# A new step order for a fused patch-embedding, attention and mixture-of-experts kernel, with paired PSUM banks from the sixth expert

**Trace summary.** How to read it: one execution, slowest core, us unless ns; L and a number is a source line. 1 busy time by engine, 2 the same in 40 slices (tenths; PEclk the granted TensorE clock), 3 DMA queues, 4 the chain that set the end, 5 groups by cost and what they waited for, 6 DMA issues and landing times.

```text
span 230.9 us, 5598 instructions
## 1 busy us (share of the span) xinstructions
PE 219.0 (95%) x2317; PEld 118.9 (51%) x2317; DVE 137.6 (60%) x387; ACT 100.8 (44%) x146; POOL 32.8 (14%) x55
## 2 busy tenths in 40 slices
PE   8799999999978989999999999999999999999992
PEld 7676797777647424443643533434343345333551
DVE  0870255684996797847596476456564374344483
ACT  2001332477143533456435556653655553554450
POOL 5050020300530200000200120302320000000323
PEclk9999999999999999999999999999999999999998
DMA  7999920000002999229990019994299930000022
GB/s 261 411 407 419 408 92 4 0 0 3 3 0 81 241 223 207 45 80 236 237 221 18 0 61 226 238 216 94 91 239 228 214 70 3 1 0 3 3 46 48
DMA packets 10378, 31.04 MB, mean 134 GB/s; under 512 B 5512, under 2 KB 6120, under 8 KB 8688
## 3 DMA queue, kind: packets, MB, share of 16 engines
q1 hardware_dynamic: 10284, 30.64, 48.2%
q10 hardware_dynamic: 68, 0.03, 0.1%
HBM read 29.28 MB, written 1.34 MB: 133 GB/s over the span
## 4 chain that ended last, share of the span: by engine, by line
PE 83%; DVE 6%; DMA 4%; issue 2%; ACT 2%; POOL 0%; POOLq 0%; SPq 0%; DVEq 0%; ACTq 0%
PE ps L535 24%; PE ps L547 22%; PE ps L369 12%; DMA big<-in_x 4%; PE ps L461 4%; PE ps L419 3%; PE ps L469 2%; PE ps L475 2%; PE ps L437 2%; PE ps L479 2%; PE ps L563 1%; ACT w1raw L755 1%; PE ps L584 1%; PE ps L512 1%; PE ps L446 1%
## 5 line engine op out<-in xcount | busy, mean ns | idle before, releaser
L755 ACT ACTIVATE w1raw<-ps 128x1024 f32<-128x1024 f32 (+1 forms) x65 | 65.6, 1010 | 51.4 <-PE ps L535 51.3
L535 PE MATMUL ps<-xg,w1r 64*64 64x512 f32 (+1 forms) x520 | 67.8, 592 | 1.3 <-ACT w1raw L755 1.3
L547 PE MATMUL ps<-w1raw,w2r 64*64 64x512 f32 (+1 forms) x520 | 66.4, 582 | 0.0
L1003 DVE TENSOR_TENSOR xg<-h,big 128x512 f32<-128x512 f32 x64 | 44.9, 715 | 26.5 <-PE ps L535 24.6
L547 PEld LDWEIGHTS ps<-w1raw,w2r 64*64 64x64 f32 x520 | 19.8, 132 | 32.7 <-issue 18.4
L535 PEld LDWEIGHTS ps<-xg,w1r 64*64 64x64 f32 x520 | 17.7, 132 | 29.6 <-issue 24.1
L369 PE MATMUL ps<-big,wf 64*64 64x256 f32 (+1 forms) x512 | 27.9, 371 | 1.7 <-DMA big<-in_x 1.7
L369 PEld LDWEIGHTS ps<-big,wf 64*64 64x64 f32 x512 | 21.4, 133 | 6.6 <-DMA big<-in_x 1.9
L1183 POOL TENSOR_TENSOR gwt<-st,mhalf 128x8 f32<-128x8 f32 x4 | 6.9, 1731 | 74.5 <-DVE st L944 74.5
L1190 POOL TENSOR_TENSOR st<-st,mhalf 128x8 f32<-128x8 f32 (+1 forms) x5 | 7.7, 1536 | 69.2 <-DVE st L1022 64.6
L461 PE MATMUL ps<-G,kvs 128*128 128x512 f32 (+3 forms) x48 | 14.0, 441 | 0.0
(11 more groups left out here) (235 smaller groups left out, 227.2 us busy)
## 6 DMA issues: line engine op xcount, KB each, us to landing
big<-gate_rows SPq DMA_DIRECT2D x8, 768.0 KB, 14.8
big<-in_x SPq DMA_DIRECT2D x2, 2304.0 KB, 14.9
big<-gate_rows SPq DMA_DIRECT2D x8, 512.0 KB, 9.8
big<-in_x SPq DMA_DIRECT2D x2, 1792.0 KB, 19.6
big<-gate_rows SPq DMA_DIRECT2D x8, 384.0 KB, 6.5
big<-gate_rows SPq DMA_DIRECT2D x16, 128.0 KB, 2.8
big<-gate_rows SPq DMA_DIRECT2D x8, 256.0 KB, 4.2
w1raw<-in_w SPq DMA_DIRECT2D x1, 1024.0 KB, 26.6
```

The lines of the kernel that those rows point to most:

```text
L535: last = mm(ps[cols, pair + g, t], w1r[rows, e, cols], xg[rows, n % 3, t], start=True, stop=True)
L547: last = mm(ps[D * g:D * g + D, BANK_Y + f, t], w2r[rows, e, :], hr[rows, n % 2, g, t], start=False, stop=e == NE - 1, skip_group_check=True)
L755: fn(hr[:, n % 2, :, t], ps[:, pair:pair + 2, t], ACT.Relu).then_inc(relu_ok, 1)
L1003: tt(xg[:, n % 3, :], h[:, k, :], gbs[:, k % 2, e, :], ALU.mult).then_inc(xg_ok, 1)
```

**Timings so far.**

- time, median of 3 runs: 234.17 us (232.86 to 234.29)
- the profiled execution's own time: 232.7 us
- its span: 230.9 us
- TensorE (PE) busy: 219.0 us, 95%
- VectorE (DVE) busy: 137.6 us, 60%
- ScalarE (ACT) busy: 100.8 us, 44%
- GpSimd (POOL) busy: 32.8 us, 14%
- mean granted clock of TensorE: 0.997
- TensorE busy, 0 to 10 us: 7.63 of 10 us
- TensorE busy, 60 to 80 us: 17.47 of 20 us
- TensorE busy, 80 to 90 us: 8.72 of 10 us
- TensorE busy, 90 to 140 us: 50.00 of 50 us
- TensorE busy, 140 to 160 us: 19.49 of 20 us
- TensorE busy, 160 to 220 us: 60.00 of 60 us
- TensorE busy, 220 to 231 us: 6.05 of 11 us

**Reference program.**

```python
# tokens: 16 overlapping patches of 16 steps for each of 64 variables, rfft, then a matmul
x_emb = concat([rfft(patches).real, rfft(patches).imag]) @ W.T       # (4, 1024, 64)
h = concat([cls_tok, x_emb], axis=1)                                # 1025 tokens
# attention with time weights, on layernorm(h)
k = exp(clip(xk @ Wk, -60, 30)); v = xv @ Wv; r = xr @ Wr
wkv = einsum('tu,buc->btc', W, k * v)                               # W: causal weights of time
h = h + (sigmoid(r) * wkv / cumsum(k)) @ Wo
# mixture of experts on layernorm(h): 16 experts, top 2, F = 128
top2 weights = softmax(top_k(x @ gate_w + gate_b, 2))
moe = sum over the 2 experts of weight * (relu(x @ w1[e] + b1[e]) @ w2[e] + b2[e])
h = h + layernorm(x + moe) * gamma + beta
```

**Modification.**

`("KV", 3)`, `("Q", 2)`, `("Q2", 2)`, `("W", 2)` and `("R", 3)` leave `BETWEEN` for the end of `FILL`, `TWO_FROM` goes from 10 to 5, and the other steps get new places. No step is added, dropped or changed in what it computes.

```diff
--- before.py
+++ after.py
@@ -43,28 +43,28 @@
 BANK_Y, PAIR_A, PAIR_Z = 4, 0, 6
 
 FILL = (
-    ("E", 0), ("E", 1), ("E", 2), ("E", 3), ("E", 4), ("P", 0), ("C", "x"), ("E", 5), ("P2", 0), ("E", 6),
-    ("E", 7), ("H", 0), ("E", 8), ("C", "rot"), ("V1", 0), ("C", "kv"), ("E", 9), ("W2", 0), ("GR", 0), ("H", 1),
-    ("E", 10), ("E", 11), ("E", 12), ("E", 13), ("C", "c0"), ("BC", 0), ("C", "att"), ("C", "norm"), ("C", "C0"),
-    ("KV", 0), ("R", 0), ("V1", 1), ("KT", 0), ("E", 14), ("E", 15), ("H", 2), ("H", 3), ("Q", 0), ("Q2", 0),
-    ("W", 0), ("F", 0), ("BC", 1), ("AT", 0), ("S2", 0), ("KV", 1), ("R", 1), ("LG", 0), ("KT", 1), ("Q", 1),
-    ("WR", 0), ("V1", 2), ("LT", 0), ("V1", 3), ("G", 0), ("Q2", 1), ("W", 1), ("WR", 1), ("GT", 0), ("BC", 2),
-    ("BC", 3), ("AT", 1), ("S2", 1), ("KV", 2), ("X", 0), ("LG", 1), ("KT", 2), ("R", 2), ("I", 0), ("X", 1),
-    ("X", 2), ("F", 2),
+    ("E", 0), ("E", 1), ("E", 2), ("E", 3), ("E", 4), ("GR", 0), ("E", 5), ("E", 6), ("E", 7), ("P", 0), ("P2", 0),
+    ("C", "x"), ("H", 0), ("H", 1), ("E", 8), ("E", 9), ("E", 10), ("C", "rot"), ("V1", 0), ("W2", 0), ("C", "kv"),
+    ("E", 11), ("E", 12), ("V1", 1), ("C", "c0"), ("BC", 0), ("C", "att"), ("C", "norm"), ("C", "C0"), ("KV", 0),
+    ("E", 13), ("R", 0), ("KT", 0), ("Q", 0), ("Q2", 0), ("BC", 1), ("E", 14), ("E", 15), ("H", 2), ("F", 0),
+    ("H", 3), ("W", 0), ("KV", 1), ("R", 1), ("V1", 2), ("AT", 0), ("S2", 0), ("KT", 1), ("V1", 3), ("WR", 0),
+    ("BC", 2), ("Q", 1), ("LG", 0), ("KV", 2), ("WR", 1), ("LT", 0), ("G", 0), ("R", 2), ("Q2", 1), ("W", 1),
+    ("F", 2), ("GT", 0), ("BC", 3), ("KT", 2), ("AT", 1), ("S2", 1), ("Q", 2), ("X", 0), ("KV", 3), ("LG", 1),
+    ("X", 1), ("X", 2), ("Q2", 2), ("W", 2), ("I", 0), ("R", 3),
 )
 
 BETWEEN = {
-    0: (("Q", 2),), 3: (("LT", 1), ("G", 1)), 4: (("KV", 3),), 5: (("Q2", 2), ("W", 2), ("GT", 1)), 6: (("R", 3),),
-    7: (("AT", 2), ("KT", 3)), 11: (("Q", 3), ("Q2", 3), ("S2", 2)), 12: (("LG", 2), ("LT", 2), ("W", 3)),
-    13: (("X2", 0),), 15: (("Y", 0), ("AT", 3)), 16: (("G", 2), ("S2", 3)), 18: (("LG", 3), ("GT", 2)),
-    21: (("LT", 3),), 22: (("G", 3),), 24: (("GT", 3),), 25: (("T", 0),), 31: (("U", 0), ("X2", 1)),
-    32: (("Y", 1), ("V", 0), ("T", 1)), 38: (("U", 1),), 40: (("V", 1), ("C", "turn")), 42: (("C", "turn2"),),
-    45: (("X2", 2),), 46: (("C", "gates"),), 47: (("C", "gates2"), ("C", "z"), ("Y", 2), ("C", "z2")),
-    51: (("C", "spread"), ("C", "h")), 57: (("C", "y"), ("C", "add")), 59: (("T", 2), ("C", "out")),
-    60: (("C", "out2"), ("U", 2)), 62: (("C", "out3"), ("V", 2), ("X2", 3)), 63: (("Y", 3), ("T", 3), ("U", 3)),
+    3: (("LT", 1),), 6: (("G", 1),), 8: (("GT", 1), ("AT", 2), ("KT", 3)),
+    11: (("Q", 3), ("Q2", 3), ("S2", 2), ("LG", 2), ("LT", 2), ("W", 3)), 13: (("G", 2),),
+    14: (("AT", 3), ("S2", 3)), 15: (("X2", 0), ("Y", 0), ("LG", 3), ("GT", 2)), 19: (("LT", 3),), 23: (("G", 3),),
+    26: (("GT", 3),), 28: (("T", 0),), 31: (("U", 0), ("X2", 1), ("Y", 1)), 32: (("V", 0), ("T", 1)),
+    33: (("U", 1),), 40: (("V", 1), ("C", "turn")), 41: (("C", "turn2"), ("C", "gates"), ("C", "gates2")),
+    45: (("X2", 2),), 47: (("Y", 2), ("C", "z"), ("C", "z2")), 48: (("C", "spread"),),
+    50: (("C", "h"), ("C", "y"), ("C", "add")), 54: (("C", "out"), ("T", 2)), 57: (("U", 2), ("V", 2)),
+    61: (("C", "out2"), ("C", "out3")), 62: (("X2", 3),), 63: (("Y", 3), ("T", 3), ("U", 3)),
 }
 
-TWO_FROM = 10
+TWO_FROM = 5
 NORM_LATE = 4
 PARTS = (0, 1, 2, 4, 7, 11, 17)
```

**Effect.** Run time went down by 1.3%.

The changed kernel took 230.48 us (median of 4 runs, 230.23 to 230.87), the kernel before 233.51 us in the same comparison: a ratio of 0.987, with a 95% interval of 0.983 to 0.992. The two profiled executions have spans of 230.9 us before and 228.8 us after.

The account below looks back on a forecast made before the run. TensorE was taken to bound the kernel, so only its idle time could be won: 1 us ahead of the experts, 0.65 us at transitions, 0.4 us at block 1's sum; 234.17 - 2.1 = 232.1 us, range 229.8 to 234.6.

Parts of the forecast that it names:

- No step is added or dropped, so TensorE's work stays and only its idle time can be won: Whole kernel: TensorE is busy 219.0 of 230.9 us and that work stays; about 4.3 us idle in the middle can be won.
- price of a transition: Early experts, first layer to first layer: 2.37 us on one pair of banks against 1.72 us with two pairs.
- By itself the move of the five steps is worth nothing: Ahead of the second expert: 5.2 us of TensorE work moved, first expert some 5 us later, later experts get it back.
- One microsecond ahead of the experts: Attention's 1.5 us wait for VectorE shrinks, but the receptance of block 2 waits for its keys: 1 us saved.
- Two transitions on one pair instead of three, 0.65 us: Early experts: two pairs from the sixth, no steps between experts 2 to 4, two one-pair transitions counted: 0.65 us saved.
- The sum of block 1 earlier, 0.4 us: The sum goes ahead of an expert's scaling: 0.4 us saved of the 0.51 idle from 140 to 160 us.
- The way to the other side: Strongest slower case: two gate delays leave TensorE idle 3 us more ahead of the experts, 236.7 us; slower by over 1%: 0.12.
- The class token's gates in one piece: Slower case, on VectorE and ScalarE: these gates, now standing together, delay scaling and relu; no separate size given.
- The gates behind the moved work: Slower case: block 0's later attention and logits push its gates back; TensorE idles 3 us more ahead of the experts.

**Why the change made the kernel faster by 1.3%, and where the prediction held.**

**The main cause.** TensorE is busy for 95% of the kernel, and the change lets the same matmuls on it follow each other with fewer and shorter stops. From the input's arrival on, the profile counts 0.8 us less idle and 1.1 us less busy time; another 0.2 us is an earlier arrival of the input. Like for like, 1.06 of the 2.1 us lie ahead of the first expert, 0.36 us in the first ten experts, 0.65 us from there to the last, nothing in the tail. The 0.65 us are the sum of block 1, which now stands earlier on VectorE: with it alone put back, its wait returned and cost 0.92 us. For the rest no single edit is enough. The moved steps with the early second pair, in the old order, took 232.6 to 232.9 us where the clock stayed up and 234.3 to 234.6 us where it did not; the new order alone took 239.1 us, some 2.2 us of it from a lower clock; the new order with the moved steps but with one pair up to the tenth expert took 234.25 us; all three together take 230.5 us, where the kernel before takes 232.7 us in most runs. So the new order pays only with the other two. The early second pair by itself in the old order was not run, nor was the pair with the new order but without the moved steps.

- The new order puts the keys, the receptance and the far sums of block 2 ahead of the turning of block 0's gates (L498; TensorE's timeline, first before, then after). No attention step waits 1.5 us for VectorE any more, but the gates come 4.7 us later, and from there to the first expert's first layer at least 8 us pass in every trace. Where TensorE had nothing else to do, 8.3 us went by for the store, the load and the scaling.

```profile
66.92 0.44 PE L498 MATMUL ps<-cst,gwt 128*128 128x128 f32 x2 [0.49 <-DVE gwt L991]
```

```profile
71.63 0.41 PE L498 MATMUL ps<-cst,gwt 128*128 128x128 f32 x2
```

- The moved keys of block 3 and the weighted sum of block 2 are what TensorE does in that time. With them it idles 0.28 us of those 8.8 us; without them, 3.9 us of 8.3. Taking them out again, with one pair up to the tenth expert in both kernels, cost 4.3 us by the spans, an estimated half of it through the lower clock that followed the idle time.
- Moving them takes away steps that hid the relu between early experts, and in the new order the gates of block 1 and the attention of block 2 stand only behind the ninth expert, so that the first layers of experts 6 to 10 have no cover. The second pair from the sixth expert pays for that: with one pair up to the tenth, five transitions of 2.38 us instead of 1.72 cost 3.26 us.

**No step is added or dropped, so TensorE's work stays and only its idle time can be won.** No work was added or dropped, but the second half does not hold as it was read: from the input's arrival on, the profile counts 1.1 of the 1.9 us as busy time and only 0.8 us as idle time. Part of what a stop costs counts as busy. The forecast's price of a transition between two experts' first layers holds both parts, because it was taken from start to start (0.65 us, where the listed wait is 0.43); its term for the sum of block 1, read from idle time, was too small for that.

**By itself the move of the five steps is worth nothing.** That was right as a balance: 5.3 us more ahead of the first expert and as much less behind it, and 232.6 to 232.9 us, the time of the kernel before, for the moved steps with the early pair at the upper clock. The first expert starts 4.2 us later, where some 5 us were said. What the forecast missed is what the moved steps are for: in the new order they fill the time in which the gates are stored and loaded, worth 4.3 us there.

**One microsecond ahead of the experts.** 1.06 us came, but only in part for the reason given, so the closeness is partly luck. The forecast took its 1 us from a wait of 1.5 us for the normalized sum less a smaller one that the receptance of block 2 would get for its keys. The first did go, and with it a wait of 0.49 us for the gates; the second came too, and at 1.25 us it was larger than thought (TensorE's timeline of the changed kernel):

```profile
65.09 1.09 PE L437 MATMUL ps<-XX,wrot 64*64 64x256 f32 x16 [1.25 <-DVE kvs L897]
```

That is 0.76 us. Behind the wait that went, the output matmuls of attention (L469) need 0.22 us less until the next group starts, and 0.19 us are the earlier arrival of the input, most likely chance (10.32 to 10.37 us in four other runs of the same order up to there, 10.20 us here). The new wait of 0.28 us at the turning of the keys (L446) costs nothing: with it these matmuls take 1.68 us up to the experts, and took 1.70 us before.

**Two transitions on one pair instead of three, 0.65 us.** The first ten experts gave 0.36 us. The price of a transition was right, as the run with one pair up to the tenth expert showed, and the fifth to sixth first layer did go from 2.37 to 1.74 us. What failed is the count of the other stops. The relu is still waited for between the second and third expert, 0.27 us, which the forecast left out with two more waits. The receptance of block 3 waits 0.69 us for its keys, and the fourth expert 0.64 us for its scaled tokens, which on VectorE stand behind the reciprocal and the weighted sum of block 2, which themselves start only when the gates' rows for the third expert have landed (VectorE's timeline after):

```profile
84.00 0.69 DVE L1003 TENSOR_TENSOR xg<-h,big 128x512 f32<-128x512 f32 x1 [1.29 <-DMA big<-gate_rows]
84.61 1.74 DVE L918 RECIPROCAL er<-er 128x256 f32<-128x256 f32 x1
86.28 0.63 DVE L925 TENSOR_TENSOR rw<-ps,C 128x512 f32<-128x512 f32 x1
```

**The sum of block 1 earlier, 0.4 us.** Right in kind, too small. The trace lists a wait of 0.51 us before; like for like the stretch that holds it gained 0.65 us, and with this step alone put back, a wait of 0.74 us was listed and first layer to biases took 0.92 us longer. In these traces a stop of TensorE cost more than the wait that is listed for it (0.92 us for 0.74, 0.65 us for 0.43); why was not shown.

**The way to the other side.** Two delays were feared. The class token's gates in one piece delayed nothing on TensorE: after the change it is busy without a gap from 100 to 220 us. The gates behind the moved work, with TensorE idle ahead of the experts, did not come in this kernel but is just what the new order does without the moved steps: 3.9 us idle and 239.1 us, where the forecast put 3 us and 236.7 us on it.

**The size.** The forecast was 2.1 us less than the kernel before, and the traces show 2.1. That the sum fits so well is luck, for its errors cancel: 1.06 us for 1, 0.36 us for 0.65 and 0.65 us for 0.4. It lay 1.6 us above the measured 230.5 us, since it started from 234.17 us. The measured medians lie 3.0 us apart because two of the four runs of the kernel before took 234.2 and 234.3 us. Of 30 later runs of it 25 took 232.5 to 233.1 us with mean granted clocks of 0.992 to 0.997, 3 took 234.1 to 234.3 us with 0.988, and 2 took 237.2 us with 0.98. Against 232.7 us, where most of them lie, the change is worth 2.2 us, 0.9% rather than 1.3%. The changed kernel's four lie within 0.64 us. That its lack of a wait as long as 1.5 us keeps the clock up in all of them fits, and four runs do not prove it.

**What to carry to other kernels.**

On a saturated engine, count the time that a round trip through memory takes (here 8 us from turned gates to the first scaled tokens) and give that engine independent work of the same length to do meanwhile; bringing other work ahead of the round trip without keeping some for it cost more here than it saved (239.1 against 232.7 us). Move work out from between dependent steps only together with the second buffer that replaces it as cover. And test the parts of a reordering in pairs: here neither half alone was faster than the kernel before, and one was 2.7% slower.

**What the runs showed of the hardware.**

The same wait of 1.5 us of TensorE, at the same place of the same order of instructions up to there, was followed by the full granted clock of 1.00 (2.4 GHz) in the trace of the kernel before and by 0.50 (1.2 GHz), from about 70 to 73 us, in two traces of kernels that had only moved later steps. It costs 1.6 us, more than the wait itself. The Trainium skill (TensorE: Matmul & The Clock Gate, Part 1: The HAM clock gate) lists these two states of the clock, says that "the default state is throttled, and activity releases the throttle", and that the number of matmuls at the lower one at a kernel's start varies between runs of one kernel. The traces agree on the levels (0.50 and 1.00). What varies here is a fall in the middle of the kernel: 10 runs of one kernel lie at two levels of time 1.6 us apart.

A stretch filled with matmuls of ones was no sure guard: in one trace the clock fell to 0.52 within it, behind the narrow matmuls of the logits and an earlier wait of 0.48 us. What decided that is open.
